# Sixteen parts for the top-k candidates, one count per unit, two-part row maxima and a division moved to the output projection

**Trace summary.** One profiled execution on the slowest core, in us unless ns is written; L12 is line 12 of the kernel. 1 busy time (PEld: TensorE's weight loads), 2 busy tenths in 40 slices (PEclk: granted clock), 3 DMA queues, 4 the chain that ended last, 5 costly groups with the idle time before them and its releaser, 6 DMA issues. The chain is left out here.

```text
span 4252.7 us, 69708 instructions
## 1 busy us (share of the span) xinstructions
PE 3414.5 (80%) x18661; PEld 1465.2 (34%) x18662; DVE 2954.4 (69%) x10569; ACT 2416.9 (57%) x3825; POOL 103.2 (2%) x179
## 2 busy tenths in 40 slices
PE   6433757778877887877597799999997699999989
PEld 5222523333333333333354232222223233333346
DVE  4312568988898878898324788888885688878841
ACT  1211247776677767777211477777774366666641
POOL 0000100000000000000100000000001000000011
PEclk8655768887798777898798799999998799999989
DMA  3211110000000000000001100000000100000000
GB/s 130 75 41 38 41 34 8 8 15 8 9 8 9 8 9 15 8 8 2 30 1 65 50 16 16 15 15 15 15 16 12 55 15 20 13 15 19 14 1 20
DMA packets 61143, 96.98 MB, mean 23 GB/s; under 512 B 12176, under 2 KB 46490, under 8 KB 60316
## 3 DMA queue, kind: packets, MB, share of 16 engines
q1 hardware_dynamic: 55675, 87.71, 6.3%
q10 hardware_dynamic: 5152, 5.71, 0.4%
HBM read 66.70 MB, written 25.89 MB: 22 GB/s over the span
## 5 line engine op out<-in xcount | busy, mean ns | idle before, releaser
L933 ACT ACTIVATE work<-ps 128x512 f32<-128x512 f32 (+1 forms) x2688 | 1524.0, 596 | 618.5 <-PE ps L812 298.1
L808 PE MATMUL ps<-q_stack,k_stack 100*128 100x512 bf16 (+1 forms) x2688 | 1031.6, 405 | 279.8 <-ACT work L933 250.8
L990 DVE TENSOR_REDUCE part_max<-ps 128x1 f32<-128x1024 f32 (+1 forms) x1024 | 1086.3, 1102 | 182.6 <-PE ps L792 173.6
L792 PE MATMUL ps<-k_stack,q_stack 97*128 97x512 bf16 (+1 forms) x3072 | 851.3, 384 | 147.0 <-DMA k_stack<-k_parts 68.3
L826 PE MATMUL ps<-work,v_head 128*32 128x512 f32 (+1 forms) x5376 | 871.1, 653 | 12.1 <-issue 12.1
L808 PEld LDWEIGHTS ps<-q_stack,k_stack 100*128 100x128 bf16 (+1 forms) x2688 | 242.6, 100 | 1139.2 <-ACT work L933 965.0
L1006 DVE MAX8 hT<-scratch 128x8 f32<-128x80 f32 (+1 forms) x2560 | 378.9, 228 | 178.6 <-ACT scratch L917 159.2
L792 PEld LDWEIGHTS ps<-k_stack,q_stack 97*128 97x128 bf16 x3072 | 277.4, 103 | 502.6 <-issue 121.5
L1006 DVE MAX8 hT<-hT 128x8 f32<-128x80 f32 (+1 forms) x2560 | 374.4, 227 | 33.1 <-ACT hT L917 33.1
L812 PE MATMUL ps<-neg_ident,scratch 128*128 128x128 bf16 (+1 forms) x3328 | 371.4, 241 | 0.0
L812 PEld LDWEIGHTS ps<-neg_ident,scratch 128*128 128x128 bf16 (+1 forms) x3328 | 296.6, 110 | 130.8 <-issue 55.2
(11 more groups left out here) (161 smaller groups left out, 2870.9 us busy)
## 6 DMA issues: line engine op xcount, KB each, us to landing
q_parts<-work SPq DMA_DIRECT2D x32, 384.0 KB, 2.5
q_stack<-q_parts SPq DMA_DIRECT2D x64, 192.0 KB
k_parts<-work SPq DMA_DIRECT2D x28, 384.0 KB, 2.5
q_stack<-max_T SPq DMA_DIRECT2D x576, 1.0 KB
q_stack<-q_parts SPq DMA_DIRECT2D x64, 128.0 KB
k_stack<-k_parts SPq DMA_DIRECT2D x32, 192.0 KB
k_stack<-k_parts SPq DMA_DIRECT2D x32, 150.1 KB
k_stack<-k_parts SPq DMA_DIRECT2D x32, 128.0 KB
```

What stands on the lines that cost most here:

```text
L792: last = nc.tensor.matmul(ps[:, bank + (k0 - lo) // 512, 0:w], q_stack[0:A_ROWS, e, q:q + P], k_stack[0:A_ROWS, e, k0:k0 + w], start=True, ...
L808: last = nc.tensor.matmul(out, k_stack[0:B_ROWS, e, u * P:u * P + w], q_stack[0:B_ROWS, e, c * QC:(c + 1) * QC], start=True, stop=True)
L933: act.activation(probs[0:w, slot_of(e, c, u), :], ps[0:w, bank_of(e, c, u), :], ACT.Exp).then_inc(p_ok, 1)
L990: nc.vector.reduce_max(part_max[:, c % 2, a:a + 1], s, axis=AX.X).then_inc(a_read, 1)
```

**Old kernel.**

| what | value |
|---|---|
| median of three runs | 4256.58 us |
| profiled execution, its span | 4252.7 us |
| VectorE (DVE) busy, whole span | 2954.4 us, 69% |
| ScalarE (ACT) busy, whole span | 2416.9 us, 57% |
| TensorE (PE) busy, whole span | 3414.5 us, 80% |
| top-k stage | about 520 to 2020 us, 64 units |
| 1000 to 1800 us (inside the top-k stage) | PE 632.7, DVE 676.0, ACT 572.6 us busy, clock 0.79 |
| 2500 to 3000 us (full self-attention) | PE 486.3, DVE 417.2, ACT 373.6 us busy, clock 0.98 |
| 3500 to 4000 us (cross attention) | PE 486.1, DVE 401.6, ACT 342.5 us busy, clock 1.00 |

**Task.**

```python
scores = jnp.einsum('bqhd,bkhd->bhqk', q, k) / jnp.sqrt(jnp.float32(D)).astype(h.dtype)   # 16 heads, 2048 x 1601
top_s, top_i = jax.lax.top_k(scores, TOPK)                                               # TOPK = 16
attn = jax.nn.softmax(top_s, axis=-1)
vg = jnp.take_along_axis(v_bh[:, :, None, :, :], top_i[..., None], axis=3)
o = jnp.einsum('bhqk,bhqkd->bqhd', attn, vg).reshape(B, L, C)
return o @ w_co + b_co
```

**Patch.** The selection takes 16 parts of about 100 keys (128 candidates, not 160). The four counts of a unit become one instruction over four tiles whose count goes to a small buffer, with a copy from there; the check compares the sum of four rows with 64. The row maximum is kept in two bf16 parts, in all attentions, which takes two `split_step`s and one of three DMAs away. The attention stages store the undivided sums (`raw`, 17 columns for each head); the inversion and the multiplication move to the start of each output projection, ahead of its transposes.

```diff
-B_ROWS = STACK + 4
+B_ROWS = STACK + 3
-PARTS = 20
+PARTS = 16
...
-            elif i == 1:
-                nc.vector.tensor_tensor(rest, top, part[0], ALU.subtract).then_inc(step, 1)
-            elif i == 2:
-                nc.vector.tensor_copy(part[1], rest).then_inc(step, 1)
             else:
-                nc.vector.tensor_tensor(part[2], rest, part[1], ALU.subtract).then_inc(done, 1)
+                nc.vector.tensor_tensor(part[1], top, part[0], ALU.subtract).then_inc(done, 1)
...
                     def note_counts(h, e, c):
                         g = NQC * h + c
-                        for i in range(QT):
-                            last = nc.vector.tensor_scalar(reached[:, i, :], cand[:, i, :], tops[:, c % 2, i, TOPK - 1:TOPK], None,
-                                                           ALU.is_ge, ALU.add, accum_out=counts[:, bass.ds(g * QT + i, 1)])
-                        last.then_inc(counted, 1)
+                        wait(dve, kept, g - 1)
+                        nc.vector.scalar_tensor_tensor(
+                            reached, cand, 0.0, tops[:, c % 2, :, TOPK - 1:TOPK].to_broadcast([P, QT, CANDS]), ALU.add,
+                            ALU.is_ge, accum_out=count_now[:, c % 2:c % 2 + 1]).then_inc(counted, 1)
...
                         nc.vector.tensor_copy(thrs[:, here], tops[:, c % 2, :, TOPK - 1]).then_inc(checked, 1)
+                        dve.wait_ge(counted, g + 1)
+                        nc.vector.tensor_copy(counts[:, bass.ds(g, 1)], count_now[:, c % 2:c % 2 + 1]).then_inc(kept, 1)
...
-                    def add_groups(h, e, c):
+                    def finish(h, e, c):
                         g = NQC * h + c
                         dve.wait_ge(o_ps, g + 1)
-                        wait(dve, o_step, 2 * g)
                         nc.vector.tensor_reduce(
-                            o_sum[:, 0:QT, :], ps[:, 7, :].rearrange("p (i j n) -> p i n j", i=QT, j=4)[:, :, 0:D + 1, :],
+                            raw[:, c * QT:(c + 1) * QT, bass.ds(h * RAW, RAW)],
+                            ps[:, 7, :].rearrange("p (i j n) -> p i n j", i=QT, j=4)[:, :, 0:RAW, :],
                             axis=AX.X, op=ALU.add).then_inc(o_read, 1)
-
-                    def invert(h, e, c):
-
-                        g = NQC * h + c
-                        dve.wait_ge(o_read, g + 1)
-                        nc.vector.reciprocal(o_rec[:, 0:QT, :], o_sum[:, 0:QT, D:D + 1]).then_inc(o_step, 1)
-
-                    def divide(h, e, c):
-                        g = NQC * h + c
-                        dve.wait_ge(o_step, 2 * g + 1)
-                        nc.vector.tensor_tensor(tok[:, c * QT:(c + 1) * QT, bass.ds(h * D, D)], o_sum[:, 0:QT, 0:D],
-                                                o_rec[:, 0:QT, :].to_broadcast([P, QT, D]), ALU.mult).then_inc(o_step, 1)
...
                     def transposes(c):
+                        pe.wait_ge(norm_ok, NT * r + (c + 1) * QT)
                         for k in range(CB):
                             for i in range(QT):
                                 last = nc.tensor.transpose(ps[:, (2 * c + k) % 4, i * P:(i + 1) * P],
-                                                           tok[:, c * QT + i, k * P:(k + 1) * P], ident[:, :])
+                                                           normal[:, (c % 2) * QT + i, k * P:(k + 1) * P], ident[:, :])
...
+                    def normalise(c):
+                        if c >= 2:
+                            dve.wait_ge(t_ok, BANKS * r + 2 * (c - 1))
+                        for i in range(QT):
+                            t = c * QT + i
+                            nc.vector.tensor_tensor(normal[:, (c % 2) * QT + i, :].rearrange("p (h n) -> p h n", h=H),
+                                                    heads[:, t, :, 0:D], o_rec[:, t, :].unsqueeze(2).to_broadcast([P, H, D]),
+                                                    ALU.mult).then_inc(norm_ok, 1)
+
+                    nc.vector.reciprocal(o_rec[:, :, :], heads[:, :, :, D]).then_inc(inverse, 1)
+                    dve.wait_ge(inverse, r + 1)
+                    normalise(0)
+                    normalise(1)
                     for t in range(NT):
+                        if t % QT == 0 and 0 < t < (NQC - 1) * QT:
+                            normalise(t // QT + 1)
+                        dve.wait_ge(norm_ok, NT * r + t + 1)
                         dve.wait_ge(o_ps, NT * r + t + 1)
```

More of the change, by code:

```diff
@@ L60 @@
 THR_MAX = 2.0 ** 40
+RAW = D + 1
 PT_SLOTS = 8
@@ L105, in build @@
         hT = sb("hT", [P, CB, TOK])
[L106 removed]
+        tok_all = sb("tok", [P, NT * H * RAW])
+        tok = tok_all[:, 0:NT * C].rearrange("p (t n) -> p t n", t=NT)
+        raw = tok_all[:, :].rearrange("p (t n) -> p t n", t=NT)
         ctxT = sb("ctxT", [P, CB, CTX])
@@ L168, in build @@
         reached = w_qkv[:, 0, 0:QT * CANDS].rearrange("p (i n) -> p i n", i=QT)
-        counts, edges, thrs = (w_qkv[:, 1, i * NQT:(i + 1) * NQT] for i in range(3))
+        edges, thrs = (w_qkv[:, 1, i * NQT:(i + 1) * NQT] for i in range(2))
+        counts = w_qkv[:, 1, 2 * NQT:2 * NQT + UNITS]
+        count_now = w_qkv[:, 1, 2 * NQT + UNITS:2 * NQT + UNITS + 2]
         bad = w_qkv[:, 0, 0:NQT]
@@ L496, in split_step @@
         def split_step(dve, n, i, step, base, done):
-            top, rest = neg_max[:, 0, 0:n], neg_max[:, 1, 0:n]
-            part = [max_parts[:, i * n:(i + 1) * n] for i in range(3)]
+            top = neg_max[:, 0:n]
+            part = [max_parts[:, i * n:(i + 1) * n] for i in range(2)]
             dve.wait_ge(step, base + 1 + i)
@@ L503, in split_step @@
                 nc.vector.tensor_copy(part[0], top).then_inc(step, 1)
-            elif i == 1:
-                nc.vector.tensor_tensor(rest, top, part[0], ALU.subtract).then_inc(step, 1)
-            elif i == 2:
-                nc.vector.tensor_copy(part[1], rest).then_inc(step, 1)
             else:
-                nc.vector.tensor_tensor(part[2], rest, part[1], ALU.subtract).then_inc(done, 1)
+                nc.vector.tensor_tensor(part[1], top, part[0], ALU.subtract).then_inc(done, 1)
         def split_max(dve, n, step, base, done):
-            for i in range(4):
+            for i in range(2):
                 split_step(dve, n, i, step, base, done)
@@ L517, in window_attention @@
             (loaded0, loaded1, v_ready, a_ready, step, parts_ok, mT_ok, mT_out, mrow_in, st_ok, p_ok, pv_ok, acc_out,
-             o_ps, o_read, o_step) = (sem(f"{pfx}_{n}") for n in (
+             o_ps, o_read) = (sem(f"{pfx}_{n}") for n in (
                  "loaded0", "loaded1", "v_ready", "a_ready", "step", "parts", "mT", "mT_out", "mrow_in", "st", "p", "pv", "acc_out",
-                  "o_ps", "o_read", "o_step"))
+                  "o_ps", "o_read"))
             loaded = [loaded0, loaded1]
@@ L543, in max_rows @@
                         sp.wait_ge(mT_out, h + 1)
-                        for part in range(3):
+                        for part in range(2):
                             sp.dma_start(q_stack[MAX_ROW + part:MAX_ROW + part + 1, e, :].rearrange("o (t q) -> o t q", q=P),
@@ L694, in attention @@
                 a_after = [list(range(cut[i], cut[i + 1])) for i in range(len(groups))]
-            MC = 3 * QT
-            (loaded0, loaded1, v_ready, a_ready, a_read, m_step, parts_ok, mT_ok, mT_out, mrow_in, st_ok, p_ok, pv_ok, acc_out, o_ps, o_read,
-             o_step) = (sem(f"{pfx}_{n}") for n in (
+            MC = 2 * QT
+            (loaded0, loaded1, v_ready, a_ready, a_read, m_step, parts_ok, mT_ok, mT_out, mrow_in, st_ok, p_ok, pv_ok, acc_out, o_ps, o_read
+             ) = (sem(f"{pfx}_{n}") for n in (
                  "loaded0", "loaded1", "v_ready", "a_ready", "a_read", "m_step", "parts", "mT", "mT_out", "mrow_in", "st", "p", "pv",
-                 "acc_out", "o_ps", "o_read", "o_step"))
+                 "acc_out", "o_ps", "o_read"))
             loaded = [loaded0, loaded1]
@@ L703, in attention @@
             if topk:
-                t_step, passed, copied, thr_ok, marks_d, marks_a, counted, checked = (sem(f"{pfx}_{n}") for n in (
-                    "t_step", "passed", "copied", "thr", "marks_d", "marks_a", "counted", "checked"))
+                t_step, passed, copied, thr_ok, marks_d, marks_a, counted, kept, checked = (sem(f"{pfx}_{n}") for n in (
+                    "t_step", "passed", "copied", "thr", "marks_d", "marks_a", "counted", "kept", "checked"))
             bound = [j * nk // PARTS for j in range(PARTS + 1)]
@@ L1163, in add_bad @@
                         then(nc.vector.tensor_tensor(bad, bad, bad2, ALU.add))
-                    then(nc.vector.tensor_scalar(bad, counts, float(TOPK), None, ALU.not_equal))
-                    then(nc.vector.tensor_tensor(bad2, edges, thrs, ALU.is_ge))
+                    then(nc.vector.tensor_tensor(bad, edges, thrs, ALU.is_ge))
+                    then(nc.vector.tensor_tensor(edges, thrs, thrs, ALU.mult))
```

(19 more changed lines are left out.)

76 lines of the change are left out of this document (25 added, 51 removed).

**Outcome.** The edit cost 6.0% of the run time.

The changed kernel takes 4502.0 us (median of four, 4498.73 to 4514.4) against 4251.85 us before in the same comparison: a ratio of 1.0603, with a 95% interval of 1.056 to 1.0647. It is 250 us slower. The profiled execution has a span of 4512.3 us, before 4252.7 us.

What follows compares the result with a forecast made beforehand. VectorE was taken to bound only the top-k stage, and that in part; TensorE was taken to bound full self-attention and cross attention. Sum: 4257 - 185 - 5 + 24 + 5 = 4096 us, range 4000 to 4170.

Steps and rivals of the forecast that it cites:

- The step on the redone units: Second pass after top-k: 16 parts flag by chance about one row of 32768; unit estimated 50 us, likeliest case 5 us.
- The prediction's own way to a slower time: Second pass: several heads' rows cluster, six or more units are flagged and redone, giving 4300 us; slower had chance 0.02.
- The step on VectorE: Top-k stage: VectorE, bounding it in part, sheds 3.9 us a unit; mean gain 2.9 us, times 64: 185 us.
- The hope for the clock: Top-k stage: a denser TensorE may also keep its clock up; no separate size given.
- The projections: Four output projections: each starts with a 1.8 us reciprocal, then multiplications, about 6 us on the path; 24 us more together.
- The tails of the other attentions: Full self-attention and cross attention, TensorE's (486 of 500 us): shorter tails there bring about 5 us.

**Why the prediction was wrong.**

The prediction was 4096 us, faster, within 4000 to 4170; the kernel took 4502.0 us, slower.

**The main cause is that three of 64 top-k units (a unit is one head and 512 queries) are computed a second time, serially, after the stage, since the check of their selection raised a flag.** From the check of the selection to the next projection the changed kernel takes 241.3 us, and the kernel before, which redoes none, 34.9 us: 206.4 of the 259.6 us between the two profiled spans (some 3.7 of the 206.4 us belong to the moved division). Two causes add up. The single count over four tiles, put into the kernel before alone, makes two units be redone (4377.5 us, 134.2 us between check and projection). The 16 parts, put in alone, make one be redone (4327.1 us, 71.2 us). 134.2 + 71.2 = 205.4 us. With the second pass left out the changed kernel took 4281.5 us.

**The step on the redone units** said that the parts flag about one row by chance and put 5 us for it into the likeliest case, with an estimated 50 us a unit. The parts did flag one unit, for 71 us, so that term was too small by 66 us; with one row expected by its own count, it had itself the grounds to put in a whole unit. The larger share was not in the prediction at all: it took the new count for the same count in one instruction. It is not. The comparison of four tiles with a broadcast tensor flagged two units where four comparisons with a scalar flag none; with only these put back, and the same buffer and the same check of the sum, the kernel took 4249.7 us (ratio 0.9992, 0.9964 to 1.002). The prediction's own way to a slower time, many rows with clustered winners, six or more flagged units and 4300 us, is not what happened: three units were enough, and two of them came from the count.

**The step on VectorE** said that it bounds the top-k stage in part, because at the high clock it is busy for 54.75 of 60 us, and that 3.9 us less of it brings 185 us. The stage took 1497.3 us instead of 1489.5, no gain, and within what executions of one kernel differ by. First, the size was off: the busy time fell by 2.1 us a unit. Consecutive `MAX8` (the 8 largest of a part) overlap: 40 of them took 5.81 us (145 ns each, with a mean duration of 227 ns) and 32 longer ones 5.33 us, so the parts save 1 us and not 2.1, in the one place that was timed in each kernel. The rest of the shortfall, 0.7 us, was not split; the four counts, one behind the other, overlap in the same way (one every 0.30 us at 374 ns each). Second, and this decided it, none of it was on the path. VectorE's waits for ScalarE's copies of the scores rose from 136.0 to 260.1 us, and TensorE and ScalarE are never listed as waiting for VectorE between 600 and 1900 us. The unit is set by TensorE and ScalarE, which wait for each other in program order: 288.2 us for ScalarE's exponentials on TensorE and 216.5 us back, in 1400 us. With half the exponentials left out, 2.5 us of ScalarE in a unit, the stage fell by 139 us in the changed kernel and by 127 us in the one before, a part of it perhaps by the granted clock, which rose to 0.86 (against the shortest stage with whole exponentials, 1460.9 us at 0.84, 98 us are left). Between these two stages 7.5 us are left although VectorE's busy share is 84% in one and 93% in the other. The rule of the Trainium skill, page "Perfetto Trace Analysis", section "Identifying the Most-Contended Engine", is to optimise first the engine with the highest occupancy. Of the engines that it judges by their occupancy that is VectorE here, at 86% against 73% for ScalarE; TensorE, which it judges by other measures, is left out of this comparison. These runs do not agree: it was the engine that could be relieved without effect. Its section "Optimization Strategy" goes on to the gaps and to what ends them, and the waits here do point to the pair that counts.

**The hope for the clock** did not come true: TensorE did the same work in the same time, and the granted clock in the stage was 0.80 for 0.81.

**The projections** were predicted to cost 24 us together. From the first addition of each on they cost 38.8 us (10.8, 10.7, 10.2 and 7.1 us), and with the part ahead of that addition three of them cost 13.0, 14.4 and 11.0 us: some 53 us for the four, an estimate from these three and 10.7 + 3.7 us for the second. The reciprocal took 1.75 us as estimated. Missed was that the multiplications of the later chunks stand between the additions, so that TensorE's next transposes start late: VectorE waits 3.8 and 3.6 us for products after them. With the division put back, and 20 parts, the kernel took 4382.1 us instead of 4435.6 us; the spans differ by 57.3 us, 10 us of it in the top-k stage at another clock, so 47 us are the division's net price.

**The tails of the other attentions** were to bring 5 us. Full self-attention and cross attention, timed to the first addition of their projection, took 2.9 and 3.3 us more, but the start of the moved division in them takes 4.2 and 3.7 us, so the attentions themselves were shorter by 1.3 and 0.4 us. No run here isolates this.

**What stays open.**

Which candidates the single count counts otherwise, and in which direction, no run shows. The Trainium skill, page "Vector Engine (DVE) Microarchitecture Reference", section "3.2 Anatomy of a single slice", has the comparison `IS_GE` as IEEE-correct. No run here shows the values that the two instructions compared, so that the comparison itself differs is not shown. A near tie of the 16th and 17th score is likely but an argument only. Changed last bits alone, from two-part maxima in the window attention, made one unit be redone with the old counts, and by its place in the loop over the flags it is one of the two that the single count flags. In the reference's scores, computed in fp32, the three closest such pairs are 2.4e-7, 3.5e-7 and 6.9e-7 of their value apart, a few last bits, and lie in three units. What sets the clock's differences between the kernels (0.80 to 0.84 in the top-k stage, with stage times from 1497 down to 1461 us) was not tried either; executions of one kernel differ in the clock too (13 of the kernel before: 4226.87 to 4272.95 us).

**What to carry to other kernels.**

Before you shorten the busiest engine, look for someone who waits for it: an engine at 86% that nobody waited for was worth nothing here, and the test is to take as much from the engine that is waited for. A check with an expensive fallback is part of the cost: price one fallback from the chain that it runs, count how many the data will give, and treat every change to the check or to the rounding ahead of it as able to change that number. Take the cost of short instructions in a row from the length of the row, not from the mean duration of one.

**What the runs showed of the hardware.**

- One VectorE instruction that compares 4 x 160 fp32 candidates with a broadcast tensor and accumulates (815 ns) did not flag the same units as four that compare 160 with a scalar (374 ns each): two of 64 units against none, on the same scores.
- `MAX8` of 80 and of 100 elements took 227 and 247 ns but followed each other every 145 and 167 ns.
- A reciprocal of 256 elements for each partition took 1753 ns, where 16 elements took 253 and 4 elements 177 ns: close to a line.
- Over these kernels the length of the top-k stage went with the granted clock more than with VectorE's work: 1461 and 1472 us at 0.84, 1476 and 1477 us at 0.83, 1487 to 1490 us at 0.81, 1494 to 1497 us at 0.80. Which of the two follows from the other no run shows.
